# Reading the down weights of an expert in place, by a register, instead of from a copy

## The chip, the cores and the metric

The kernel runs on one NeuronCore of one Trainium2 chip. The metric is the device time of one execution in microseconds (us), the median of several executions. Five engines take part, each with its own instruction stream: TensorE (PE in the profile; PEld is its loading of weights, PEldq its sequencer), VectorE (DVE; DVEq its sequencer), ScalarE (ACT), GpSimd (POOL) and SyncE (SP), which here only issues DMAs. They meet at semaphores.

## The reference

`x` holds 32 x 64 = 2048 tokens of 128 numbers. Four blocks follow one another, each added to `x` with a gate: an attention with 16 heads, a mixture of experts, an mLSTM cell and a quantised feed-forward. The change lies in the second:

```
logits = xf @ Wr;  probs = softmax(logits);  topk_p, topk_i = top_k(probs, 2)
shared = new_gelu(xf @ Wfc_s + bfc_s) @ Wproj_s + bproj_s
for e in range(8):
    h = new_gelu(xf @ Wfc[e] + bfc[e]) @ Wproj[e] + bproj[e]
    routed = routed + h * gate[:, e:e + 1]
```

`Wfc[e]` is 128 x 512 (the up weights) and `Wproj[e]` 512 x 128 (the down weights), all float32. `gate` is zero but for the two experts of a token.

## The kernel before, in words

Only the two chosen experts of a token are computed. Each token's row is scattered by indirect DMA into the table `slots_x` in DRAM, sorted by expert, and read back as `xs`: NS = 39 slot tiles of 128 rows, each of which belongs to one expert. Which one is known only at run time; VectorE writes the numbers of the 39 experts into `tile_i`.

All weights lie in SBUF from early on, in `w_all`: 8 experts and the shared one, W_ALL = 1156 float32 a partition for each (512 up, 512 down, 4 bias, 128 bias of the result). Since an instruction's address is fixed unless a register gives it, VectorE reads the number of the tile's expert into a register (`value_load`, L1153) and copies the whole record of that expert into one of three buffers `w_now` (L1156). All other engines read `w_now` at fixed addresses.

The order of the work is written out by hand, engine by engine; semaphores alone hold the engines together. For slot tile j:

- `transpose_slots(j)`: TensorE transposes `xs` (L986); `slots_transposed(j)`: VectorE copies the result to `xsT` (L1161).
- `up_slots(j)`: four products of `w_now` and `xsT` (L993). TensorE waits for `xsT`, for the copy of the weights and for the Gelu of tile j-2.
- ScalarE's four Gelu instructions (L922), 128 columns each, write `hs`.
- `down_slots(j)`: four products of `hs` and the down weights (L1003). TensorE waits for the Gelu of tile j and for the result of tile j-2.
- `result(j)`: VectorE adds the bias and writes `xs` (L1167); GpSimd sends the rows to `tokens_y` by indirect DMA (L896).

TensorE's loop runs, for each j, transpose j+2, up j+1, down j:

```
            for j in range(NS):
                if j + 2 < NS:
                    transpose_slots(j + 2)
                if j + 1 < NS:
                    up_slots(j + 1)
                down_slots(j)
```

VectorE's loop runs, for each j, `slots_transposed(j+2)`, `result(j)`, `weights_of(j+3)`. The weights of tiles 0 to 2 are copied ahead of the loop, while the slot rows are still on their way from DRAM. The helper `ge` (L75) issues a wait. A wait that doesn't fit on the instruction after it becomes an instruction of its own, EVENT_SEMAPHORE, which the engine's sequencer carries out. When the last result is in DRAM, SyncE reads the table back and the mLSTM stage begins.

Of the kernel before, what the change touches and what calls it, by code (L numbers as in the profile page):

```python
# [27 lines left out]
P = 128  # L28
NB, S, D = 32, 64, 128
# [8 lines left out]
E, HID = 8, 512  # L38
NC = HID // P
# [1 line left out]
NBLK = TOK // BLK  # L41
TB = BLK // P
NS = 2 * T + E - 1
W_UP, W_DN, W_B, W_BP = 0, HID, 2 * HID, 2 * HID + NC
W_ALL = W_BP + D
ROW, TO, SECOND = D + 2, D, D + 1
NOWHERE = 1.0e6
H1, DH = 4, 32
# [23 lines left out]
def ge(eng, sem, value):  # L72

    if value > 0:
        eng.wait_ge(sem, value)  # L75
# [43 lines left out]
def flamingo(nc, x, ctx_d, mask, g_xattn, g_ffn, wq, bq, wk, bk, wv, bv, wo, bo,  # L119
             wfc_s, bfc_s, wproj_s, bproj_s, wr, wfc, bfc, wproj, bproj,  # L120
             ig_w, ig_b, fg_w, fg_b, onorm, w1, conv_w, conv_b, w2, out):
    with ExitStack() as ctx:
        def sb(name, shape, dt=F32):
            return ctx.enter_context(nc.sbuf_tensor(name, shape, dt))
# [25 lines left out]

        b.w_all = sb("w_all", [P, E + 1, W_ALL])
        b.bfc_rows = sb("bfc_rows", [(E + 1) * NC, P])
# [32 lines left out]
        b.ones_bf = sb("ones_bf", [65, P], BF16)  # L185
        clear_semaphores(nc, b)
        experts(nc, b)
        clear_semaphores(nc, b)
        mlstm(nc, b)
# [598 lines left out]
def experts(nc, b):  # L788
# [9 lines left out]
    with ExitStack() as ctx:  # L798
        def sb(name, shape, dt=F32):
            return ctx.enter_context(nc.sbuf_tensor(name, shape, dt))  # L800

        s = Semaphores()
# [6 lines left out]
        bank, X, lg, ident, tg, w_all, gate, rank, earlier = (  # L809
            b.bank, b.X, b.lg, b.ident, b.tg, b.w_all, b.gate, b.rank, b.earlier)  # L810
# [20 lines left out]
        tile_i = sb("tile_i", [P, NS], I32)  # L831
# [2 lines left out]
        h = sb("h", [P, 2, NC, BLK])  # L834
        xs = sb("xs", [P, NS, ROW])
        xsT = sb("xsT", [P, 3, P])
        w_now = sb("w_now", [P, 3, W_ALL])
        hs = sb("hs", [P, 2, NC, P])
        to_f = sb("to_f", [P, NS])
        to_i = sb("to_i", [P, NS], U32)  # L840
# [3 lines left out]
        @block.sync  # L844
        def _(sp):

            sp.wait_ge(s.scattered, 16 * 2 * T)
            xd = b.slots_x.rearrange("(t p) d -> p t d", p=P)
            for i in range(4):
                r = slice(CUTS[i], CUTS[i + 1])  # L850
                sp.dma_start(xs[:, r, :], xd[:, r, :]).then_inc(x_in[i], 16)

            sp.wait_ge(s.y_out, 16 * NS)
            yd = b.tokens_y.rearrange("(t p k) d -> k p t d", p=P, k=2)
            for g in range(4):
                r = slice(4 * g, 4 * g + 4)
                for k, to in enumerate(tokens_results(b)):
                    sp.dma_start(to[:, r, :], yd[k][:, r, :]).then_inc(b.back_in[g], 16)
# [67 lines left out]
        @block.tensor  # L926
        def _(pe):
            pe.wait_ge(b.shared_in, 80)
            nbt = (E + 1) * NC
            pe.transpose(bank[5][:, 0:nbt], b.bfc_rows[:, :], ident[0:nbt, 0:nbt]).then_inc(s.bT_mm, 1)  # L930

            def up(i):

                for c in range(NC):
                    ge(pe, s.gelu, NC * (i - 1) + c + 1)
                    pe.matmul(bank[c][:, :], w_all[:, E, W_UP + P * c:W_UP + P * c + P], b.xT2[:, BLK * i:BLK * i + BLK],
                              start=True, stop=True).then_inc(s.up_mm, 1)

            def down(i):
                pe.wait_ge(s.gelu, NC * i + NC)  # L940
                ge(pe, s.upd, NBLK + i - 1 if i >= 2 else 0)
                for t in range(TB):
                    for c in range(NC):
                        mm = pe.matmul(bank[6 + i % 2][:, D * t:D * t + D], h[:, i % 2, c, P * t:P * t + P],
                                       w_all[:, E, W_DN + D * c:W_DN + D * c + D], start=c == 0, stop=c == NC - 1)
                mm.then_inc(s.dn_mm, 1)

            def count():


                pe.wait_ge(s.consts, 3)
                pe.wait_ge(s.bT, 1)
                pe.wait_ge(s.sel, 2)
                pe.matmul(bank[5][:, 0:E * T], before[:, :], sel[:, :, :], start=True, stop=False)
                pe.wait_ge(s.count, 4)
                pe.matmul(bank[5][:, 0:E * T], b.ones[:, :], cnt[:, 0, :, LAG - 1:LAG + T - 1], start=False, stop=True)
                pe.matmul(bank[4][:, 0:E], b.ones[:, :], cnt[:, 0, :, LAG + T - 1], start=True, stop=True)
                pe.matmul(bank[4][:, E:E + NS], b.ones[:, :], before[:, 0:NS], start=True, stop=True)
                pe.matmul(bank[4][:, E + NS:E + NS + T], before[:, :], b.ones[:, 0:T], start=True, stop=True).then_inc(s.count_mm, 1)

            count()
            up(0)
            up(1)
            down(0)
            for i in range(1, NBLK):
                if i + 1 < NBLK:
                    up(i + 1)
                down(i)

            pe.wait_ge(s.w_sum, 2)  # L970
            pe.wait_ge(s.tiles, 1)
            pe.matmul(bank[4][:, 0:2], b.ones[:, :], b.w_sum[:, :], start=True, stop=True).then_inc(s.total_mm, 1)


            pe.wait_ge(s.prep, 1)
            pe.wait_ge(s.slots, 1)
            for t in range(T):
                mm = pe.matmul(bank[5][:, 2 * H1 * t:2 * H1 * (t + 1)], b.ctxT[:, P * t:P * t + P],
                               wkv[:, :, :].rearrange("p i h -> p (i h)"), start=True, stop=True)
            mm.then_inc(s.gate_mm, 1)  # L980

            def transpose_slots(j):
                if j in CUTS:
                    pe.wait_ge(x_in[CUTS.index(j)], 16)
                ge(pe, s.xs_copy, j - 1)
                pe.transpose(bank[j % 2][:, 0:P], xs[:, j, 0:D], ident[:, :]).then_inc(s.xs_mm, 1)  # L986

            def up_slots(j):
                pe.wait_ge(s.xs_copy, j + 1)
                pe.wait_ge(s.w_copy, j + 1)  # L990
                ge(pe, s.s_gelu, j - 1)
                for c in range(NC):
                    mm = pe.matmul(bank[2 + j % 2][:, P * c:P * c + P], w_now[:, j % 3, W_UP + P * c:W_UP + P * c + P], xsT[:, j % 3, :],  # L993
                                   start=True, stop=True)
                mm.then_inc(s.s_up, 1)

            def down_slots(j):
                pe.wait_ge(s.s_gelu, j + 1)
                ge(pe, s.y, j - 1)
                if j < 2:  # L1000
                    pe.wait_ge(s.upd, 2 * NBLK)
                for c in range(NC):
                    mm = pe.matmul(bank[6 + j % 2][:, 0:D], hs[:, j % 2, c, :], w_now[:, j % 3, W_DN + D * c:W_DN + D * c + D],  # L1003
                                   start=c == 0, stop=c == NC - 1)
                mm.then_inc(s.s_dn, 1)

            pe.wait_ge(s.gelu, NC * NBLK)
            transpose_slots(0)
            transpose_slots(1)
            up_slots(0)  # L1010
# [7 lines that stand above are left out]
        @block.vector  # L1018
        def _(dve):
# [132 lines left out]
            def weights_of(j):  # L1152
                e = dve.value_load(tile_i[0:1, j:j + 1], min_val=0, max_val=E - 1)  # L1153
                ge(dve, s.s_dn, j - 2)
                ge(dve, s.y, j - 2)
                dve.tensor_scalar_mul(w_now[:, j % 3, :], w_all[:, bass.ds(e, 1), :].rearrange("p a n -> p (a n)"), 1.0).then_inc(s.w_copy, 1)  # L1156

            def slots_transposed(j):
                dve.wait_ge(s.xs_mm, j + 1)
# [12 lines left out]
            for j in range(3):  # L1172
                weights_of(j)
# [11 lines left out]
            for j in range(NS):  # L1185
                if j + 2 < NS:
                    slots_transposed(j + 2)
                if j == 2:
                    destinations()
                result(j)  # L1190
                if j + 3 < NS:
                    weights_of(j + 3)
# [572 lines left out]
```

## Time and profile before

| | |
|---|---|
| median of 3 runs | 436.78 us |
| runs | 435.87, 436.78, 441.4 us |
| span of the profiled execution, first to last instruction | 434.7 us |
| PE busy over the span | 320.7 us (74%) |
| DVE busy | 305.3 us (70%) |
| ACT busy | 216.4 us (50%) |
| POOL busy | 215.1 us (49%) |
| L993 and L1003, products of the slot tiles | 45.0 and 41.3 us of PE |
| L1156, copies of the weights | 29.9 us of DVE, 39 times 767 ns |

Of the profiled execution the page gives the span, 434.7 us; no other time of it is given, and the span lies 2.1 us under the median of the runs. The busy shares are means over stages that have different limits. The slot tiles take the stretch from about 198 to 280 us.

### The profile page before, as it was taken

The numbers are of one execution on the slowest core, as the hardware profiler recorded it, in microseconds if no ns is written. First come the engines' busy times: TensorE is split into PE (matmuls) and PEld (weight loads), VectorE is DVE, ScalarE is ACT, GpSimd is POOL, SyncE is SP. The second block draws the span as 40 slices with busy tenths as digits, with TensorE's granted clock in tenths as the row PEclk, the third lists the DMA queues.
The fourth block names the chain that finished last, engine by engine and source line by source line (L and its number), as shares of the span: only waits on it lengthen the run. The fifth ranks groups of instructions, "written<-read, shape, count | busy, mean of one in ns | idle before, by whom it ended". The sixth has DMA issues, their size and how long they took to land. (4 is left out here: it accounts for less than half of the span.)

```text
span 434.7 us, 7701 instructions
## 1 busy us (share of the span) xinstructions
PE 320.7 (74%) x2421; PEld 234.0 (54%) x2421; DVE 305.3 (70%) x870; ACT 216.4 (50%) x565; POOL 215.1 (49%) x267
## 2 busy tenths in 40 slices
PE   4668897787862999407999999605599804889994
PEld 3345465554541578406999999504556603444552
DVE  3589999997897994702666666349425868887786
ACT  2778977877440445003555556305668806422220
POOL 5266878766753477760566767516004776000000
PEclk9889999998995699756999999955589956899998
DMA  9999400000000011119000110070000000000001
GB/s 163 284 337 239 87 2 2 1 2 2 2 2 0 1 45 56 49 49 239 30 31 31 34 31 32 16 193 1 0 2 3 0 0 2 2 2 24 1 25 50
DMA packets 38403, 22.50 MB, mean 52 GB/s; under 512 B 8738, under 2 KB 36042, under 8 KB 38362
## 3 DMA queue, kind: packets, MB, share of 16 engines
q1 hardware_dynamic: 35658, 17.57, 17.0%
q0 software_dynamic: 2272, 4.24, 3.0%
q8 instruction: 20, 0.33, 0.3%
q10 hardware_dynamic: 432, 0.20, 0.2%
q14 instruction: 21, 0.17, 0.1%
HBM read 14.12 MB, written 8.33 MB: 52 GB/s over the span
## 5 line engine op out<-in xcount | busy, mean ns | idle before, releaser
L922 ACT ACTIVATE hs<-bank,w_now 128x128 f32<-128x128 f32 x156 | 44.6, 368 | 61.2 <-PE bank L993 61.2
L896 POOL DMA_INDIRECT tokens_y<-xs,to_i x39 | 50.6, 1297 | 36.4 <-issue 19.1
L348 POOL TENSOR_TENSOR pr<-sc,smx 128x512 f32<-128x512 f32 x32 | 33.4, 1045 | 29.4 <-DVE smx L683 29.4
L1619 PE MATMUL bank<-f_w1T,f_xs 128*128 128x512 f32 x96 | 45.9, 616 | 1.8 <-ACT f_xs L1575 1.8
L551 PE MATMUL bank<-k,q 128*128 128x512 f32 x64 | 37.5, 672 | 11.4 <-ACT k L422 9.6
L993 PE MATMUL bank<-xsT,w_now 128*128 128x128 f32 x312 | 45.0, 289 | 0.5 <-DVE xsT L1161 0.5
L1156 DVE TENSOR_SCALAR w_now<-w_all 128x1156 f32 x39 | 29.9, 767 | 20.3 <-DVE xs L1167 19.3
L1003 PE MATMUL bank<-w_now,hs 128*128 128x128 f32 x312 | 41.3, 275 | 0.3 <-ACT hs L922 0.3
L993 PEld LDWEIGHTS bank<-xsT,w_now 128*128 128x128 f32 x312 | 39.5, 198 | 3.4 <-DVE xsT L1161 1.7
L889 POOL DMA_INDIRECT slots_x<-x2n,slot_i x32 | 33.5, 1048 | 14.6 <-issue 9.4
L1003 PEld LDWEIGHTS bank<-w_now,hs 128*128 128x128 f32 x312 | 38.0, 192 | 0.5 <-ACT hs L922 0.5
L353 POOL TENSOR_TENSOR pr<-pr,rec 128x512 f32<-128x512 f32 x32 | 34.3, 1076 | 0.0
L422 ACT ACTIVATE k<-bank,bias_k,pair 128x256 f32<-128x256 f32 x64 | 32.5, 573 | 0.2
L1590 ACT ACTIVATE f_hs<-bank 128x512 f32<-128x512 f32 x16 | 9.6, 597 | 39.8 <-PE bank L1620 39.8
L1619 PEld LDWEIGHTS bank<-f_w1T,f_xs 128*128 128x128 f32 x96 | 17.7, 197 | 18.6 <-issue 18.6
L679 DVE SCALAR_TENSOR_TENSOR sc<-bank,maskf 128x512 f32<-128x512 f32 x32 | 21.6, 676 | 7.9 <-PE bank L551 6.6
L433 ACT ACTIVATE pt<-bank 128x512 f32<-128x512 f32 x32 | 19.2, 599 | 13.5 <-PE bank L569 13.4
L986 PE MATMUL bank<-ident,xs 128*128 128x128 f32 x39 | 10.9, 285 | 20.0 <-DMA xs<-slots_x 20.0
L569 PEld LDWEIGHTS bank<-ident,pr 128*128 128x128 f32 x128 | 16.3, 148 | 15.2 <-issue 10.2
L437 ACT ACTIVATE pr<-pr 128x512 f32<-128x512 f32 x32 | 20.4, 636 | 7.5 <-POOL pr L348 7.2
L683 DVE TENSOR_REDUCE smx<-sc 128x8 f32<-128x512 f32 x32 | 22.0, 686 | 1.1
L1161 DVE COPY xsT<-bank 128x128 f32<-128x128 f32 x39 | 11.0, 285 | 15.9 <-PE bank L986 15.9
(290 smaller groups left out, 739.7 us busy)
## 6 DMA issues: line engine op xcount, KB each, us to landing
slots_x<-empty SPq DMA_DIRECT2D x3, 845.0 KB, 12.7
xs<-slots_x SPq DMA_DIRECT2D x3, 780.0 KB, 8.6
w_all<-in_L_ffn_Wfc SPq DMA_DIRECT2D x8, 256.0 KB, 6.1
w_all<-in_L_ffn_Wproj SPq DMA_DIRECT2D x8, 256.0 KB, 5.9
X<-in_x SPq DMA_DIRECT2D x4, 256.0 KB, 4.2
ctx_tok<-in_ctx SPq DMA_DIRECT2D x4, 256.0 KB, 4.7
mask_i<-in_mask_BxSxS_ik SPq DMA_DIRECT2D x2, 512.0 KB, 7.0
xT<-tokens_y SPq DMA_DIRECT2D x4, 256.0 KB, 4.6
```

The source lines that it names most:

```text
L348: pool.tensor_tensor(pr[:, u % 2, bi, :, :], sc[:, bi, :, :], smx[:, bi, :].unsqueeze(2).to_broadcast([P, NJ, S]), ALU.subtract).then_inc( ...
L353: pool.tensor_tensor(pr[:, u % 2, bi, :, :], pr[:, u % 2, bi, :, :], rec[:, u % 2, NJ * bi:NJ * bi + NJ].unsqueeze(2).to_broadcast([P, NJ, ...
L422: act.activation(k8[:, u % 2, i, :], bank[0][:, UT:2 * UT], ACT.Identity, bias=bias_k[:, i:i + 1], scale=pair[:, i:i + 1]).then_inc(s.qk, 1)
L551: pe.matmul(bank[4 + bi][:, :].rearrange("p (i k) -> p i k", k=S), q2[:, u % 2, bi, :], k8[:, u % 2, :, S * bi:S * bi + S], start=True, st ...
L683: dve.tensor_reduce(smx[:, bi, :], sc[:, bi, :, :], AX_X, ALU.max).then_inc(s.smax, 1)
L889: pool.indirect_dma_start(b.slots_x, bass.IndirectOffsetOnAxis(ap=slot_i[:, t, k:k + 1], axis=0), b.x2n[:, t, :], None).then_inc(s.scatter ...
L896: pool.indirect_dma_start(b.tokens_y, bass.IndirectOffsetOnAxis(ap=to_i[:, j:j + 1], axis=0), xs[:, j, 0:D], None, bounds_check=2 * TOK - ...
L922: mm = act.activation(hs[:, j % 2, c, :], bank[2 + j % 2][:, P * c:P * c + P], ACT.Gelu_apprx_tanh, bias=w_now[:, j % 3, W_B + c:W_B + c + 1])
L993: mm = pe.matmul(bank[2 + j % 2][:, P * c:P * c + P], w_now[:, j % 3, W_UP + P * c:W_UP + P * c + P], xsT[:, j % 3, :], start=True, stop=True)
L1003: mm = pe.matmul(bank[6 + j % 2][:, 0:D], hs[:, j % 2, c, :], w_now[:, j % 3, W_DN + D * c:W_DN + D * c + D], start=c == 0, stop=c == NC - 1)
L1156: dve.tensor_scalar_mul(w_now[:, j % 3, :], w_all[:, bass.ds(e, 1), :].rearrange("p a n -> p (a n)"), 1.0).then_inc(s.w_copy, 1)
L1619: pe.matmul(bank[t % 2][:, :], xs[:, tap, P * t:P * t + P], w1T[:, tap, :], start=tap == 0, stop=False)
```

## The change

`w_all` gets another order of its columns: up weights, biases, bias of the result, down weights. VectorE's copy stops ahead of the down weights: 644 columns in place of 1156, and `w_now` shrinks to that. TensorE reads the expert's number into a register of its own in `down_slots`, after that function's waits, and the four products of L1003 take the down weights from `w_all` at an address that the register gives. Ahead of the first transpose TensorE also waits for `tile_i` and for the DMAs of the experts' weights.

```diff
-W_UP, W_DN, W_B, W_BP = 0, HID, 2 * HID, 2 * HID + NC
-W_ALL = W_BP + D
+W_UP, W_B, W_BP = 0, HID, HID + NC
+W_DN = W_BP + D
+W_ALL = W_DN + HID
...
-        w_now = sb("w_now", [P, 3, W_ALL])
+        w_now = sb("w_now", [P, 3, W_DN])
...
                 if j < 2:
                     pe.wait_ge(s.upd, 2 * NBLK)
+                e = pe.value_load(tile_i[0:1, j:j + 1], min_val=0, max_val=E - 1)
                 for c in range(NC):
-                    mm = pe.matmul(bank[6 + j % 2][:, 0:D], hs[:, j % 2, c, :], w_now[:, j % 3, W_DN + D * c:W_DN + D * c + D],
+                    mm = pe.matmul(bank[6 + j % 2][:, 0:D], hs[:, j % 2, c, :],
+                                   w_all[:, bass.ds(e, 1), W_DN + D * c:W_DN + D * c + D].rearrange("p a n -> p (a n)"),
                                    start=c == 0, stop=c == NC - 1)
                 mm.then_inc(s.s_dn, 1)
 
             pe.wait_ge(s.gelu, NC * NBLK)
+            pe.wait_ge(s.tile_no, 1)
+            pe.wait_ge(b.experts_in, 16 * (2 * E + 1))
...
-                dve.tensor_scalar_mul(w_now[:, j % 3, :], w_all[:, bass.ds(e, 1), :].rearrange("p a n -> p (a n)"), 1.0).then_inc(s.w_copy, 1)
+                dve.tensor_scalar_mul(w_now[:, j % 3, :], w_all[:, bass.ds(e, 1), 0:W_DN].rearrange("p a n -> p (a n)"), 1.0).then_inc(s.w_copy, 1)
```

TensorE's instructions of one turn in the middle of the loop, before (transpose, up, down, and the next turn's transpose and up; x4 stands for the four products of a tile):

```order
L986 MATMUL bank1<-ident,xs 128x128
L993 MATMUL bank2<-xsT,w_now 128x128 x4
L1003 MATMUL bank7<-w_now,hs 128x128 x4
L986 MATMUL bank0<-ident,xs 128x128
L993 MATMUL bank3<-xsT,w_now 128x128 x4
```

The same place of TensorE now (line numbers of the changed file; ISA is an instruction on registers):

```order
L987 MATMUL bank1<-ident,xs 128x128
L994 MATMUL bank2<-xsT,w_now 128x128 x4
L1003 TENSOR_LOAD tile_i
L1003 ISA x2
L1005 ISA
L1005 MATMUL bank7<-w_all,hs 128x128
```

Three more pairs of ISA and MATMUL of L1005 follow. Between the up products and the first down product of a tile there now stand a load from SBUF into a register and three register instructions, and one more register instruction ahead of each further product.

VectorE's instructions of one turn, before:

```order
L1161 COPY xsT<-bank0 128x128
L1167 TENSOR_TENSOR xs<-bank6,w_now 128x128
L1153 TENSOR_LOAD tile_i
L1153 ISA x2
L1156 ISA
L1156 TENSOR_SCALAR w_now<-w_all 128x1156
```

The same place of VectorE now:

```order
L1166 COPY xsT<-bank0 128x128
L1172 TENSOR_TENSOR xs<-bank6,w_now 128x128
L1158 TENSOR_LOAD tile_i
L1158 ISA x2
L1161 ISA
L1161 TENSOR_SCALAR w_now<-w_all 128x644
```

The order is the same and VectorE keeps its own load; only the width of the copy changes.

## Rows read from the trace of the kernel before

**Rows 1.** Busy time by engine from 220.4 to 275.5 us, with PEclk.

```profile
core 0: us, PE busy (x) PEld busy (x) DVE busy (x) ACT busy (x) POOL busy (x), PEclk, DMA share, GB/s
...
220.40:275.50 55.10, 55.10 (x477) 53.43 (x475) 35.12 (x84) 32.06 (x114) 38.61 (x29) 1.00 0.10 32
```

**Rows 2.** Timeline of two turns: start us, duration us, engine, line, tiles.

```profile
230.21 0.97 PEld L993 LDWEIGHTS bank<-xsT,w_now 128*128 128x128 f32 x8
...
231.91 0.28 DVE L1161 COPY xsT<-bank 128x128 f32<-128x128 f32 x1
...
232.25 0.97 PEld L993 LDWEIGHTS bank<-xsT,w_now 128*128 128x128 f32 x8
...
232.30 0.29 DVE L1167 TENSOR_TENSOR xs<-bank,w_now 128x128 f32<-128x128 f32 x1
233.12 0.76 DVE L1156 TENSOR_SCALAR w_now<-w_all 128x1156 f32 x1 [0.53 <-DVE xs L1167]
233.14 0.97 PEld L1003 LDWEIGHTS bank<-w_now,hs 128*128 128x128 f32 x8
...
233.45 1.15 ACT L922 ACTIVATE hs<-bank,w_now 128x128 f32<-128x128 f32 x4 [0.90 <-PE bank L993]
233.80 0.28 DVE L1161 COPY xsT<-bank 128x128 f32<-128x128 f32 x1
234.03 0.14 PEld L986 LDWEIGHTS bank<-ident,xs 128*128 128x128 f32 x1
...
234.14 0.97 PEld L993 LDWEIGHTS bank<-xsT,w_now 128*128 128x128 f32 x8
```

**Rows 3.** First and last regular up product (tiles 2 and 38), from two timelines.

```profile
203.93 0.41 PEld L993 LDWEIGHTS bank<-xsT,w_now 128*128 128x128 f32 x3
...
275.51 0.97 PEld L993 LDWEIGHTS bank<-xsT,w_now 128*128 128x128 f32 x8 [0.17 <-DVE xsT L1161]
```

**Rows 4.** VectorE's copies and 512-column instructions by shape: busy us, mean ns.

```profile
L1156 DVE TENSOR_SCALAR w_now<-w_all 128x1156 f32 x3 | 2.3, 764 | 1.0 <-issue 0.8
...
L1114 DVE TENSOR_SCALAR tern<-tern 128x512 f32<-128x512 f32 x2 | 0.9, 464 | 0.1
```

**Rows 5.** Register instructions of VectorE's sequencer, L1153 and L1156: ns min/median/max.

```profile
L1153 DVEq TENSOR_LOAD <-tile_i x39: 299/304/559, 181.8 to 273.7; - x39
L1153 DVEq FUSED_REGOPS  x39: 190/190/212, 182.4 to 274.0; - x39
L1153 DVEq SEQ_ASSERT  x39: 23/23/35, 182.6 to 274.2; - x39
...
L1156 DVEq FUSED_REGOPS  x39: 57/57/65, 182.7 to 274.4; - x39
```

**Rows 6.** The first three copies of weights, timeline of VectorE, one by one.

```profile
182.83 0.76 DVE L1156 TENSOR_SCALAR w_now<-w_all 128x1156 f32 x1 [0.84 <-issue]
...
183.72 0.76 DVE L1156 TENSOR_SCALAR w_now<-w_all 128x1156 f32 x1
...
184.47 0.76 DVE L1156 TENSOR_SCALAR w_now<-w_all 128x1156 f32 x1
```

**Rows 7.** Gelu and first weight load of the down products, tiles 0 and 38.

```profile
201.41 1.14 ACT L922 ACTIVATE hs<-bank,w_now 128x128 f32<-128x128 f32 x4 [29.34 <-PE bank L993]
...
202.88 1.02 PEld L1003 LDWEIGHTS bank<-w_now,hs 128*128 128x128 f32 x8
...
276.70 1.14 ACT L922 ACTIVATE hs<-bank,w_now 128x128 f32<-128x128 f32 x4 [0.89 <-PE bank L993]
...
277.90 0.97 PEld L1003 LDWEIGHTS bank<-w_now,hs 128*128 128x128 f32 x8 [0.53 <-ACT hs L922]
```

**Rows 8.** Wait instructions of the sequencers of TensorE and VectorE, 220 to 276 us.

```profile
L75 PEldq EVENT_SEMAPHORE  x61: 51/51/1311, 218.9 to 275.9; - x61
...
L75 DVEq EVENT_SEMAPHORE  x56: 21/21/21, 221.1 to 274.5; - x56
```

**Rows 9.** GpSimd's sending of results, 220.4 to 275.5 us.

```profile
L896 POOL DMA_INDIRECT tokens_y<-xs,to_i x29 | 39.9, 1377 | 17.3 <-issue 16.5 <-DVE xs L1167 0.8
```

## Prediction

> **What bounds the kernel now.** I first read the busy time by stage. From 220.4 to 275.5 us, where the slot tiles run, PE is busy for the whole 55.10 us at a granted clock of 1.00, DVE for 35.12 and ACT for 32.06 [rows 1]. That looks like TensorE and nothing else, but the ends of matmuls are modelled and overlap, so I read the starts in the timeline next. In the second turn [rows 2] the up products start at 232.25, the down products at 233.14 (0.89 later), the next transpose at 234.03 (0.89) and the next up products at 234.14 (0.11): without a hole TensorE needs 1.89 us a tile. The turn before took 232.25 - 230.21 = 2.04. There the up products began 0.05 after the copy to `xsT` had ended (231.91 + 0.28 = 232.19). Two turns make 3.93, a mean of 1.97, and the extra 0.15 in every second turn is a wait for VectorE. Its chain is: result at 232.30, weights at 233.12, `xsT` at 233.80, next up products at 234.14 [rows 2]. Over the stretch, tile 2 starts at 203.93 and tile 38 at 275.51 [rows 3], 71.58 us for 36 turns, or 1.99 each.
>
> So two chains are nearly equal: TensorE's own 1.89, and 1.97 through VectorE's copy of the weights. The other wait that matters is Gelu to down products. Gelu ends at 233.45 + 1.15 = 234.60, 2.35 after its up products began [rows 2]; the down products that read it come one up stage after 234.14, at 234.14 + 0.89 = 235.03. That slack of 0.4 us is what the change spends.
>
> **The change part by part.** The narrower copy: 1156 columns take 764 ns and 512 columns of the same kind of instruction 464 [rows 4], that is 0.47 ns a column, so 644 columns take about 464 + 132 x 0.47 = 526 ns and the copy is 0.24 us shorter. VectorE's chain of two turns falls from 3.93 to 3.69, or 1.85 a turn, under TensorE's 1.89. If nothing else changed, a turn would cost 1.89: 36 x 1.89 = 68.0 in place of 71.6, a gain of 3.5 us. This is all that the copy can give, for 39 x 0.24 = 9.4 us of VectorE's time; the rest was beside TensorE's work. The copies of tiles 0 to 2 end at 184.47 + 0.76 = 185.2, while the Gelu of tile 0 starts at 201.41 ([rows 6, 7]): they are off the path and their narrowing gives nothing.
>
> The register on TensorE: the trace shows no such load there, so I bound it by VectorE's, which is the same sequence of instructions. Its pieces are 304 + 190 + 23 + 57 = 574 ns [rows 5] with holes between them. Two copies that wait for nothing but their register start 184.47 - 183.72 = 0.75 apart [rows 6], which contains the whole sequence once; in the loop it is 233.12 - 232.30 = 0.82 from the start of the result to the start of the copy, one wait instruction included [rows 2]. The waits view puts that hole of 0.53 down to the result ("DVE xs L1167"), but the result is over at 232.59; it is the register work that ends last. The sequence runs on while the engine's earlier work is still going: the load after the copy at 182.83 is done with its register work in time for a start at 183.72, with the copy itself taking 0.76 of those 0.89.
>
> On TensorE the sequence stands behind the wait for Gelu, so it cannot start early. Without a register the down products start 277.90 - (276.70 + 1.14) = 0.06 after Gelu where nothing else holds them [rows 7]. Call q the time from Gelu's end to the down products: it was 0.06 at the least, and now is 0.06 plus one sequence. I take q = 0.82 (0.06 with the middle of 0.75 and 0.82, rounded up for TensorE's own wait instruction of 0.05 against VectorE's 0.02, [rows 8]). The bounds are 0.6, if TensorE's sequencer is a fifth faster than VectorE's in everything, and 1.2, if each of some five instructions costs 0.08 more there.
>
> The rule of the Trainium skill on sequencers (Advanced Engine Details and Errata, Sequencer and Instruction Queues, Clock Domains) speaks for the lower end: TensorE's sequencer is said to run at 1.2 GHz and VectorE's at 0.96. By it, as an estimate, the sequence would take 0.8 of VectorE's, q would be 0.67 and the sum 3 us less. The one instruction that both sequencers carry out here is slower on TensorE, 51 against 21 ns [rows 8], so I don't scale.
>
> The new loop: up products of a tile, 2.35 to the end of its Gelu, q, then 1.00 from the down products to the up products two turns on (0.89 and 0.11, [rows 2]). Two turns take 2.35 + q + 1.00 = 3.35 + q, because a down stage that starts late gives the next Gelu that much more time: half the delay comes back. With q = 0.82 a turn takes 2.085. 36 turns are 75.1 in place of 71.6: +3.5. At the start Gelu of tile 0 ends at 201.41 + 1.14 = 202.55 and the down products follow 0.33 later, now q: +0.5. At the end 0.06 becomes q: +0.76. Sum **+4.7 us** (0.1 of q is worth 2.0 us; the change breaks even at q = 0.58). VectorE's chain isn't late in this loop: from the down products at 233.14 its result, copy and `xsT` end at the earliest about 2.8 later, while TensorE asks for them after 2.085 + 1.00 = 3.09.
>
> The register instruction ahead of each further product: 57 ns [rows 5] and the holes around it some 50 to 70, about 0.13 against the 0.89 / 4 = 0.22 that a product takes; I take nothing, since the sequencer gets ahead again. Upper end: 0.30 a product, +5 us (rival three). The new waits ahead of the first transpose: the experts' numbers and weights were there for VectorE's copies at 182.83 [rows 6], before the slot rows; two instructions of 0.05, nothing. GpSimd needs 1.38 a tile [rows 9] and stays hidden. The clock stays at 1.00, as a hole of 0.2 a turn is of the kind already there. The new order of columns in `w_all` moves no DMA.
>
> 434.7 + 4.7 = 439.4 us of span; with the 2.1 us by which the span lies under the median, **441.5 us**.
>
> **The rivals.** *One: the register work is hidden and the copy's gain shows.* If the sequence fitted into the slack of 0.4 us, a turn would be TensorE's 1.89: -3.5 + 0.5 at the two ends, 433.8 us. For it: half of the sequence need not depend on Gelu. Against it: it stands behind the wait in program order, and every one of VectorE's 39 takes 0.57 at the least [rows 5].
>
> *Two: TensorE pays far more, clearly slower.* The place is the hole between the up and the down products. If the load had to wait until TensorE's earlier products are through, the full 0.77 would stand in every turn, 1.89 + 0.77 = 2.66: 36 x 0.67 = +24 with 1.3 at the ends, 462 us. A sequencer slower by 51/21 = 2.4 in everything [rows 8] ends in the same place: q = 0.06 + 2.4 x 0.77 = 1.9, +4.7 + 20 x 1.08 = +26. It decides against the kernel by over 2% from q = 1.02 on. For it: the 51 ns. Against it: on VectorE the sequence doesn't wait for the engine, and TensorE's wait instructions run while products are under way (61 in 55 us in which PE never stops, [rows 1, 8]).
>
> *Three: the sequencer paces the down products.* At 0.30 a product in place of 0.22 the stage grows by 0.3 a tile, of which half comes back as above: 36 x 0.15 = 5.4 more, 447 us. For it: four register instructions that each take 57 ns plus holes, and products whose address comes from a register, which the trace doesn't show. Against it: the copy with such an address starts right behind its register instruction.
> The Trainium skill (TensorE: Matmul & The Clock Gate, Part 2, decode and dispatch) puts a matmul that is decoded in microcode at about 62 ns, one decoded by hardware at none; with two matmuls to a float32 product that would be, as an estimate, 0.13 + 0.12 = 0.25 a product, and a part of this rival.
>
> **How the numbers follow.** The likeliest case is q between 0.6 and 1.0, 437 to 445 us: 0.50. Rival one 0.08. Rival three or a q from 1.0 to 1.3, 445 to 452: 0.24. Rival two, 452 to 465: 0.18. The range runs from 437.0 (q = 0.6) to 452 and leaves out rival two and most of rival one. A measurement of this kernel tells about 2%, 8.7 us, from no change. Faster by that much has no mechanism here, since the copy's whole gain is 3.5: 0.02. Slower by it needs q over 1.02, or 0.9 with paced products: rival two and about three quarters of the case above it, 0.36. Within 2%: 0.62.
>
> **What would show it.** In the changed kernel TENSOR_LOAD and its register work on TensorE's sequencer should start some 0.05 after Gelu's end and last about 0.75; the down products should start 0.8 after Gelu, the up products no longer right behind `xsT`; the copies should take about 526 ns; turns should take a mean of 2.08. A turn of 1.89 would show rival one, a hole of 0.7 in every turn after the last up product rival two, weight loads of the down products at over 0.11 apart rival three. I am wrong if the sequence on TensorE has another length than on VectorE, or if a wait that I take as met, such as that for the weights, is not.

## The result, and the profile after

The changed kernel took 445.27 us (median of 4 runs, 443.55 to 448.93) against 436.47 us of the kernel before in the same session (4 runs): a ratio of 1.0169, 95% interval 1.0094 to 1.0245. A ratio is estimated from the single runs, without the few in a slower state of the chip (two of the four of e5_twice), and isn't the quotient of the two medians, here 1.020. The forecast was 441.5, with 437 to 452 as its range. Repeated later with 12 runs against 29 of the kernel before, the ratio was 1.0098 (1.0052 to 1.0145). So in whole runs the changed kernel is about 1% slower, and the 8.8 us between the medians of the first session hold something more. The profiled execution of the changed kernel spans 443.5 us, 8.8 more than before.

Where they lie is read from landmarks. At the end of each stage all engines meet at a barrier, and SP's DRAIN marks it. First the kernel before: end of the attention stage (the first of three), first up products of tile 0, end of the experts' stage. Columns of the first and last line: ns min/median/max, first and last start in us.

```profile
L89 SPq DRAIN  x3: 7/7/7, 137.1 to 358.7; - x3
...
199.30 1.78 PEld L993 LDWEIGHTS bank<-xsT,w_now 128*128 128x128 f32 x8 [0.57 <-DVE xsT L1161]
...
L89 SPq DRAIN  x1: 7/7/7, 287.8 to 287.8; - x1
```

The same landmarks of the changed kernel, with the up products of tiles 2 and 38 that answer to [rows 3]:

```profile
L90 SPq DRAIN  x1: 7/7/7, 141.2 to 141.2; - x1
...
202.76 1.78 PEld L994 LDWEIGHTS bank<-xsT,w_now 128*128 128x128 f32 x8 [0.57 <-DVE xsT L1166]
...
208.53 0.97 PEld L994 LDWEIGHTS bank<-xsT,w_now 128*128 128x128 f32 x8
...
283.23 0.86 PEld L994 LDWEIGHTS bank<-xsT,w_now 128*128 128x128 f32 x7
...
L90 SPq DRAIN  x1: 7/7/7, 296.2 to 296.2; - x1
```

| stretch | before us | after us | difference |
|---|---|---|---|
| attention stage, same code | 137.1 | 141.2 | +4.1 |
| to the up products of tile 0 | 62.2 | 61.6 | -0.6 |
| tile 0 to tile 2 | 4.63 | 5.77 | +1.1 |
| tile 2 to tile 38, 36 turns | 71.58 | 74.70 | +3.1 |
| to the end of the stage | 12.3 | 13.0 | +0.7 |
| the two later stages | 146.9 | 147.3 | +0.4 |

The experts' stage is 4.3 us longer (150.7 to 155.0), where the forecast had put 4.7. Another 4.1 lie in the attention stage, whose code the change doesn't touch; the experiments come back to it.

In the middle of the loop the timeline of the changed kernel now reads (start us, duration us, engine, line, tiles), as answer to [rows 2]:

```profile
231.36 0.97 PEld L994 LDWEIGHTS bank<-xsT,w_now 128*128 128x128 f32 x8
...
232.50 0.97 PEld L1005 LDWEIGHTS bank<-w_all,hs 128*128 128x128 f32 x8 [0.16 <-issue]
...
232.56 1.14 ACT L923 ACTIVATE hs<-bank,w_now 128x128 f32<-128x128 f32 x4 [0.87 <-PE bank L994]
...
232.79 0.28 DVE L1166 COPY xsT<-bank 128x128 f32<-128x128 f32 x1
...
233.49 0.97 PEld L994 LDWEIGHTS bank<-xsT,w_now 128*128 128x128 f32 x8
...
234.50 0.97 PEld L1005 LDWEIGHTS bank<-w_all,hs 128*128 128x128 f32 x8
...
235.50 0.64 PEld L994 LDWEIGHTS bank<-xsT,w_now 128*128 128x128 f32 x5
```

Gelu ends at 232.56 + 1.14 = 233.70 and the down products start at 234.50, 0.80 later; the median of tiles 12 to 37 is 0.79. The two turns take 2.13 and 2.01 us, a mean of 2.07. `xsT` is ready at 232.79 + 0.28 = 233.07, and the up products start only at 233.49: VectorE is no longer last. The engine view alone would mislead again, since PE is busy for 53.88 of 54.00 us in this stretch at a clock of 1.00; the hole of 0.16 ahead of the down products is seen in PEld, whose times aren't modelled ends:

```profile
core 0: us, PE busy (x) PEld busy (x) DVE busy (x) ACT busy (x) POOL busy (x), PEclk, DMA share, GB/s
...
230.00:284.00 54.00, 53.88 (x444) 51.22 (x443) 25.75 (x78) 29.73 (x104) 28.89 (x26) 1.00 0.10 31
```

The register instructions are there on TensorE's sequencer now, answering to [rows 5]; the first three lines are one down stage of this window, the fourth all of them:

```profile
L1003 PEldq TENSOR_LOAD <-tile_i x1: 299/299/299, 233.7 to 233.7; - x1
L1003 PEldq FUSED_REGOPS  x1: 151/151/151, 234.1 to 234.1; - x1
L1003 PEldq SEQ_ASSERT  x1: 18/18/18, 234.3 to 234.3; - x1
...
L1003 PEldq TENSOR_LOAD <-tile_i x39: 297/300/489, 206.1 to 285.6; - x39
...
L1005 PEldq FUSED_REGOPS  x156: 46/46/60, 206.9 to 286.7; - x156
```

The load starts as Gelu ends (233.7), while the up products of 233.49 are under way. And the copies, answering to [rows 4] (busy us, mean ns, idle before):

```profile
L1161 DVE TENSOR_SCALAR w_now<-w_all 128x644 f32 x39 | 19.4, 497 | 21.0 <-DVE xs L1172 19.7
```

### The profile page after: what moved, and what is told of

It is laid out like the page before. It is cut to its first block and busy times, and to the rows that moved or that the text cites. A ratio compares the mean times of both kernels' runs of the same rounds, so it can differ in the third digit from the quotient of the medians.

```text
span 443.5 us, 7975 instructions
## 1 busy us (share of the span) xinstructions
PE 328.9 (74%) x2421; PEld 238.2 (54%) x2421; DVE 295.1 (67%) x870; ACT 217.1 (49%) x565; POOL 205.9 (46%) x267
## 5 line engine op out<-in xcount | busy, mean ns | idle before, releaser
L897 POOL DMA_INDIRECT tokens_y<-xs,to_i x39 | 42.3, 1085 | 49.5 <-DVE xs L1172 48.3
L552 PE MATMUL bank<-k,q 128*128 128x512 f32 x64 | 39.8, 710 | 12.5 <-ACT k L423 9.6
L1005 PE MATMUL bank<-w_all,hs 128*128 x312 | 44.9, 287 | 1.8 <-ACT hs L923 0.8
L994 PE MATMUL bank<-xsT,w_now 128*128 128x128 f32 x312 | 43.1, 283 | 0.2 <-DVE xsT L1166 0.2
L1005 PEld LDWEIGHTS bank<-w_all,hs 128*128 128x128 f32 x312 | 38.3, 193 | 6.0 <-issue 5.1
L1161 DVE TENSOR_SCALAR w_now<-w_all 128x644 f32 x39 | 19.4, 497 | 21.0 <-DVE xs L1172 19.7
L1172 DVE TENSOR_TENSOR xs<-bank,w_now 128x128 f32<-128x128 f32 x39 | 11.4, 292 | 25.7 <-PE bank L1005 25.7
```

Of the source, the lines that this page charges most:

```text
L552: pe.matmul(bank[4 + bi][:, :].rearrange("p (i k) -> p i k", k=S), q2[:, u % 2, bi, :], k8[:, u % 2, :, S * bi:S * bi + S], start=True, st ...
L897: pool.indirect_dma_start(b.tokens_y, bass.IndirectOffsetOnAxis(ap=to_i[:, j:j + 1], axis=0), xs[:, j, 0:D], None, bounds_check=2 * TOK - ...
```

## Experiments

**The theory:** the loss in the slot tiles is the register work behind Gelu, in a loop of two turns that takes 3.35 us and q; the narrower copy gives a little back; the attention stage differs by chance. **The rivals:** something in the change slows the attention stage; the parts simply add; a delay is paid in full. The ratios are to the kernel before, run on the same chip in the same session (29 runs; median 441.59 us with the first four kernels, 440.06 with the others).

The edits shown are to the changed kernel.

**e1_layout**, the new order of columns and the two new waits ahead of the first transpose, without the register and the narrow copy:

```diff
-        w_now = sb("w_now", [P, 3, W_DN])
+        w_now = sb("w_now", [P, 3, W_ALL])
...
-                e = pe.value_load(tile_i[0:1, j:j + 1], min_val=0, max_val=E - 1)
...
-                                   w_all[:, bass.ds(e, 1), W_DN + D * c:W_DN + D * c + D].rearrange("p a n -> p (a n)"),
+                                   w_now[:, j % 3, W_DN + D * c:W_DN + D * c + D],
...
-                dve.tensor_scalar_mul(w_now[:, j % 3, :], w_all[:, bass.ds(e, 1), 0:W_DN].rearrange("p a n -> p (a n)"), 1.0).then_inc(s.w_copy, 1)
+                dve.tensor_scalar_mul(w_now[:, j % 3, :], w_all[:, bass.ds(e, 1), :].rearrange("p a n -> p (a n)"), 1.0).then_inc(s.w_copy, 1)
```

> Only the new order of the columns of w_all: VectorE copies all 1156 columns again and TensorE reads the down weights from the copy, without a register. Theory (the loss in the slot tiles is the register work behind Gelu, and the 4 us that the changed kernel lost in the attention stage, whose code is the same, are a matter of when the clock falls): as before, 435 to 438 us, a mean turn of 1.97 to 1.99 us, and the attention stage ends anywhere between 137 and 141 us. Rival (the new column order, or the place of something in memory, makes the attention stage slower): 440 to 441 us, attention ends at about 141.

Measured: 440.77 us (12 runs, 436.6 to 445.01), ratio 0.9982 (0.9937 to 1.0028). The mean turn from tile 12 on is 1.97 us. In its profile the attention stage ended at 140.6 us and the experts' stage took 151.0. By its bare median this is the rival's figure; but the kernel before itself had a median of 441.59 here, and against it the column order and the two waits cost nothing, within half a per cent. The figures of the expectation had been made on 436.5 us for before.

**e2_fixed**, the narrow copy without a register:

```diff
-                e = pe.value_load(tile_i[0:1, j:j + 1], min_val=0, max_val=E - 1)
...
-                                   w_all[:, bass.ds(e, 1), W_DN + D * c:W_DN + D * c + D].rearrange("p a n -> p (a n)"),
+                                   w_all[:, 0, W_DN + D * c:W_DN + D * c + D],
```

> The narrow copy alone: TensorE reads the down weights of expert 0 in place for every tile, at a fixed address (this leaves out the choice of the expert's down weights), so no register work stands on TensorE. Theory: the copy of about 500 ns takes VectorE's chain out of the loop, turns of 1.89 us, 3.5 us under before, 432 to 434 us. Rival (VectorE's copy never was on the path): turns stay at 1.97, 435 to 437 us.

Measured: 438.0 us (12 runs, 435.91 to 441.17), ratio 0.9936 (0.9896 to 0.9976). Its up products of tiles 2 and 38:

```profile
206.69 0.41 PEld L994 LDWEIGHTS bank<-xsT,w_now 128*128 128x128 f32 x3
...
275.73 0.41 PEld L994 LDWEIGHTS bank<-xsT,w_now 128*128 128x128 f32 x3
```

69.04 us for 36 turns, 2.5 less than before; from tile 12 on 1.89 each. The copy was on the path and its gain is real, but 2.5 us and not 3.5, as among the first turns some stay longer: tiles 4 to 8 take a mean of 2.12 each here, 2.16 before. The absolute times of the expectation missed for the same reason as above.

**e3_wide**, the register with the wide copy:

```diff
-        w_now = sb("w_now", [P, 3, W_DN])
+        w_now = sb("w_now", [P, 3, W_ALL])
...
-                dve.tensor_scalar_mul(w_now[:, j % 3, :], w_all[:, bass.ds(e, 1), 0:W_DN].rearrange("p a n -> p (a n)"), 1.0).then_inc(s.w_copy, 1)
+                dve.tensor_scalar_mul(w_now[:, j % 3, :], w_all[:, bass.ds(e, 1), :].rearrange("p a n -> p (a n)"), 1.0).then_inc(s.w_copy, 1)
```

> The register alone: TensorE reads the down weights in place by the register, VectorE still copies all 1156 columns. Theory: the loop through Gelu and the register (3.35 + 0.79 in two turns, 2.07 a turn) is longer than VectorE's (1.97), so the wide copy is hidden and the time is that of the changed kernel within 1 us. Rival (the parts add): the 3.5 us that the narrow copy gives are lost on top, 448 to 449 us against 445.

Measured: 446.24 us (6 runs, 442.94 to 447.97), ratio 1.0115 (1.0048 to 1.0182).

```profile
207.16 0.41 PEld L994 LDWEIGHTS bank<-xsT,w_now 128*128 128x128 f32 x3
...
282.46 0.30 PEld L994 LDWEIGHTS bank<-xsT,w_now 128*128 128x128 f32 x2
```

75.30 us against 74.70 of the changed kernel: 0.6 more, not 2.5 or 3.5. The parts don't add. Behind the longer loop the shorter copy buys next to nothing.

**e4_ahead**, the load ahead of the waits:

```diff
+                e = pe.value_load(tile_i[0:1, j:j + 1], min_val=0, max_val=E - 1)
                 pe.wait_ge(s.s_gelu, j + 1)
                 ge(pe, s.y, j - 1)
                 if j < 2:
                     pe.wait_ge(s.upd, 2 * NBLK)
-                e = pe.value_load(tile_i[0:1, j:j + 1], min_val=0, max_val=E - 1)
```

> The changed kernel with the load of the register moved ahead of the waits of the down products, so that only the register instruction of each product (46 to 60 ns) stands behind Gelu. Theory: the sequencer does the load while the up products run, the down products start about 0.2 us after Gelu, turns of 1.89 us, 433 to 435 us, less than both kernels. Rival (the sequencer's work itself is the limit, or a load waits until the queue is empty): turns stay at 2.07, 443 to 446 us.

Measured: 436.43 us (12 runs, 435.2 to 438.44), ratio 0.9901 (0.9865 to 0.9937): about 1% faster than the kernel before, and faster than the changed one. Tiles 2 and 38, and one Gelu with the down products that read it:

```profile
203.69 0.30 PEld L994 LDWEIGHTS bank<-xsT,w_now 128*128 128x128 f32 x2
...
239.88 1.14 ACT L923 ACTIVATE hs<-bank,w_now 128x128 f32<-128x128 f32 x4 [0.75 <-PE bank L994]
...
241.46 0.97 PEld L1005 LDWEIGHTS bank<-w_all,hs 128*128 128x128 f32 x8
...
272.71 0.30 PEld L994 LDWEIGHTS bank<-xsT,w_now 128*128 128x128 f32 x2
```

36 turns take 69.02 us, as in e2_fixed, with 39 loads on TensorE's sequencer and a register instruction ahead of each of 156 products. So the register work isn't dear; its place behind Gelu is. Gelu ends at 241.02 and the down products start at 241.46, when TensorE is through with the products ahead of them: the wait for Gelu no longer counts. The 0.2 us that the expectation named is therefore not seen, except at tile 38, where nothing else holds them: 0.15. The experts' stage takes 148.2 us, 2.5 less than before and 6.8 less than in the changed kernel. The ratio, 4.4 us of 441.59, holds more than that: in the profile the attention stage is at its short end, 137.0.

**after_again**, the changed kernel unaltered:

> The changed kernel once more, unaltered. Theory: the slot tiles take 2.07 us a turn again and the experts' stage, from the end of the attention stage to its own, 155 us against 150.7 of before; the end of the attention stage falls near 137 or near 141 us by chance, so that over many runs the kernel is 4 to 5 us slower than before, a ratio of 1.010 to 1.012. Rival (the 4 us in the attention stage belong to the change): the attention stage ends at 141 us and the ratio stays at 1.017 or more.

Measured: 445.04 us (12 runs, 439.86 to 446.32), ratio 1.0098 (1.0052 to 1.0145). Its profile repeats the first: turns of 2.07 us, the attention stage to 141.1, the experts' stage 154.5 us long. The ratio is the theory's; the attention stage at 141 in this profile too is what the rival named.

**before_again**, the kernel before unaltered:

> The kernel before once more, unaltered. Theory: the experts' stage takes 150.7 us again with turns of 1.97 us, while the attention stage ends near 137 or near 141 us by chance. Rival: the attention stage of this kernel always ends near 137 us.

Measured: 441.05 us (8 runs, 436.41 to 443.13), ratio 1.0016 (0.9955 to 1.0076). Its eight runs lie in two groups, 436.4 to 437.1 (three) and 440.4 to 443.1 (five), with nothing changed. The one that was profiled, 436.68, shows the attention stage to 137.3 us and turns of 1.97.

**e5_twice**, the number loaded twice:

```diff
                 e = pe.value_load(tile_i[0:1, j:j + 1], min_val=0, max_val=E - 1)
+                e = pe.value_load(tile_i[0:1, j:j + 1], min_val=0, max_val=E - 1)
```

> The changed kernel with the expert's number loaded twice in a row behind the waits of each down stage. Theory: q, from the end of Gelu to the down products, goes from 0.79 to about 1.43 us; since a late down stage gives the next Gelu the same time, half of it shows in a turn, 2.39 us, and the time is 12 to 13 us over the changed kernel's. Rival (the delay is paid in full in every turn): turns of 2.7 us, 24 to 25 us more.

Measured: 459.85 us (4 runs, 453.75 to 461.88), ratio 1.0388 (1.0272 to 1.0504), 2.9% or 12.8 us of 440.06 over the changed kernel's 1.0098. The profiled execution is the longest of the four, 461.88 us. One Gelu and its down products, and tiles 2 and 38:

```profile
209.60 0.55 PEld L994 LDWEIGHTS bank<-xsT,w_now 128*128 128x128 f32 x2
...
250.16 1.14 ACT L923 ACTIVATE hs<-bank,w_now 128x128 f32<-128x128 f32 x4 [1.46 <-PE bank L994]
...
252.74 0.97 PEld L1006 LDWEIGHTS bank<-w_all,hs 128*128 128x128 f32 x8 [0.61 <-issue]
...
296.83 0.30 PEld L994 LDWEIGHTS bank<-xsT,w_now 128*128 128x128 f32 x2
```

q is 252.74 - 251.30 = 1.44, and 36 turns take 87.23 us, 12.5 more than in the changed kernel; from tile 12 on a turn is 2.39. q grew by 0.65 and a turn by 0.32: half of the delay comes back, as the loop of two turns says. A full payment would be 23 us.

**e6_ahead_wide**, e4_ahead with the wide copy:

```diff
-        w_now = sb("w_now", [P, 3, W_DN])
+        w_now = sb("w_now", [P, 3, W_ALL])
...
-                dve.tensor_scalar_mul(w_now[:, j % 3, :], w_all[:, bass.ds(e, 1), 0:W_DN].rearrange("p a n -> p (a n)"), 1.0).then_inc(s.w_copy, 1)
+                dve.tensor_scalar_mul(w_now[:, j % 3, :], w_all[:, bass.ds(e, 1), :].rearrange("p a n -> p (a n)"), 1.0).then_inc(s.w_copy, 1)
```

> The load moved ahead of the waits as in the kernel e4_ahead, but with VectorE copying all 1156 columns again. Theory: with the register work off the path, VectorE's chain is last again, turns of 1.97 us and the time of before within 1 us. Rival (the gain of e4_ahead lies in reading the down weights in place, not in the shorter copy): turns of 1.89 us, 3 to 4 us under before.

Measured: 441.76 us (12 runs, 437.53 to 444.12), ratio 1.0064 (1.0022 to 1.0107). From tile 12 on a turn takes 1.98 us, 36 turns 72.00 against 71.58 before: the gain of e4_ahead is the shorter copy's. The ratio is over the 1 us that was expected. The experts' stage of its profile is 0.8 us longer than before. Part of that is the load: it stands behind the up products' wait for `xsT`, and where they wait it starts with them (both at 241.2 in one turn of this trace), so that the down products follow 0.95 after the up products and not 0.89. Where the other 2 us lie is open, and they may be a matter of the attention stage as well.

**The attention stage.** The same 6.8 us of it, first in the kernel before, then in the changed kernel (columns as above, the granted clock third from the end):

```profile
116.00:122.80 6.80, 5.13 (x79) 3.38 (x77) 5.72 (x11) 4.34 (x10) 5.21 (x8) 1.00 0.01 2
```

```profile
116.00:122.80 6.80, 6.16 (x40) 3.91 (x41) 3.28 (x10) 2.26 (x7) 4.00 (x5) 0.50 0.01 2
```

At half the granted clock (0.50, the level of 1.2 GHz) TensorE gets 40 matmuls done there and not 79 (of a mix that isn't quite the same, as the stage is some us later by then), and VectorE, ScalarE and GpSimd are busy for less of it. Over the whole stage, the scores' matmuls have a mean of 672 ns before and 710 after:

```profile
L551 PE MATMUL bank<-k,q 128*128 128x512 f32 x64 | 37.5, 672 | 11.4 <-ACT k L422 9.6 <-DVE lg L706 1.9
```

```profile
L552 PE MATMUL bank<-k,q 128*128 128x512 f32 x64 | 39.8, 710 | 12.5 <-ACT k L423 9.6 <-DVE lg L707 3.0
```

Where the stage falls behind can be read from loads that both kernels carry out. Three weight loads of the scores in the kernel before, then the same three in the changed kernel:

```profile
60.11 0.30 PEld L551 LDWEIGHTS bank<-k,q 128*128 128x128 f32 x2 [0.44 <-issue]
...
69.61 0.41 PEld L551 LDWEIGHTS bank<-k,q 128*128 128x128 f32 x2
...
110.59 0.30 PEld L551 LDWEIGHTS bank<-k,q 128*128 128x128 f32 x2
```

```profile
61.52 0.50 PEld L552 LDWEIGHTS bank<-k,q 128*128 128x128 f32 x2 [1.54 <-ACT k L423]
...
72.54 0.41 PEld L552 LDWEIGHTS bank<-k,q 128*128 128x128 f32 x2
...
111.96 0.30 PEld L552 LDWEIGHTS bank<-k,q 128*128 128x128 f32 x2
```

The changed kernel is 1.41 us late at the first, 2.93 at the second, 1.37 at the third and 4.1 at the end of the stage. Between the first and the second lies a stretch in which its clock alone is at 0.50, between the second and the third one in which that of the kernel before alone is (the changed kernel, then the kernel before):

```profile
61.40:64.80 3.40, 3.25 (x22) 1.81 (x22) 2.52 (x9) 1.32 (x3) 2.95 (x4) 0.50 0.02 5
```

```profile
100.60:104.00 3.40, 3.40 (x26) 1.80 (x25) 1.99 (x5) 1.29 (x3) 2.87 (x5) 0.50 0.02 5
```

After the third comes the stretch from 116.0, shown above. From 65 to 100 us, with both clocks at 1.00, the delay stays: it is 2.92 at the load of 66.90 us of the kernel before and 2.93 at that of 96.40. Not every such stretch counts: the clock of the kernel before is also at 0.50 from 52.8 to 56.2 us, and that loss is gone by 60.11, since the changed kernel's TensorE has to wait for ScalarE there. So 2.7 of the 4.1 us go by where the clock is low, and not by how much of the time it is: its mean over the stage is 0.93 before and 0.92 in the changed kernel. The first 1.4 us are there before 36 us, 1.07 of them by 21 us with the changed kernel's clock at 1.00, and their cause stays open, as does why the clock falls in other places.

Over ten profiles with the same attention code the stage ended near 137 us in four (137.1, 137.3, 137.0 and 137.9: before, before_again, e4_ahead, e6_ahead_wide) and at 140.0 to 141.4 in the other six. The column order, the narrow copy and the register are on both sides, in e4_ahead all three of them at 137.0, so none of them forces it. That the unaltered kernel before makes two groups of times 4 to 6 us apart fits it. Whether a change shifts how often each comes up, these runs don't settle. The times of e4_ahead all lie near that of its profile with the short stage, and 12 of the changed kernel's 16 runs took 443.5 us or more, like its two profiles with the long one, so the ratios of whole runs may hold some of this stage. The two later stages vary as well, from 146.4 us (e6_ahead_wide) to 149.3 (e5_twice).

## Why the prediction was right, and where it was off

**The copy.** 526 ns were worked out, 497 measured. It was on the path, and e2_fixed shows what it gives alone: 2.5 us over 36 turns where 3.5 were put, and a ratio of 0.9936. The mean of 1.99 before held the turns of tiles 4 to 8, which wait for other things and in e2_fixed still do. The VectorE chain that the prediction lists, up to 234.14, is that of a turn without a hole; the wait is in the turn before, behind the `xsT` of 231.91 [rows 2].

**The register.** q was put at 0.82 and is 0.79. VectorE's sequence was the right row to take it from, with some luck in the size. The middle of 0.75 and 0.82 and 0.06 make 0.845 ahead of any rounding up, 0.5 us more in the sum. Four fifths of 0.75 to 0.82 and 0.06 make 0.66 to 0.72, and not the lower bound of 0.6. And the 0.75 between two copies [rows 6] is also the length of a copy, 0.76, so that row alone doesn't size the sequence; from the start of the load to the product it is 0.75 on TensorE (233.74 to 234.50). The sequence begins with Gelu's end, as said, and runs while the up products do, so that the rival of a drained queue fell. A TensorE slower by 51 to 21 didn't come either. The Trainium skill (Advanced Engine Details and Errata, Clock Domains) gives TensorE's sequencer 1.2 GHz and VectorE's 0.96; the trace agrees for the register instructions, 151 against 190 ns and 18 against 23, while the load from SBUF, the longest piece, takes 300 against 304. Scaling VectorE's whole sequence by 0.8 would have missed q by 0.12.

**The loop.** 2.085 a turn were forecast, 2.07 came; e5_twice confirms that half of a delay comes back, e3_wide that the wide copy would be hidden. 36 turns: +3.1 for +3.5.

**The ends.** +0.7 for +0.76 behind tile 38. At the start +1.1 for +0.5: the first load took 489 ns, q was 1.00 for tile 0, and its down products ran at the lower clock, 1.48 us for what took 1.02 [rows 7]. That last piece isn't the register's: in e3_wide, with the same load, they took 0.97.

**The products' own register instructions.** 46 to 60 ns each, and eight weight loads take 0.97 us in both kernels: nothing, as put. The third rival fell.

**The base: the step that failed.** The 434.7 us of span and the 2.1 us by which the span lies under the median took one profile and three runs as the kernel's time. The profile had the attention stage at its short end, and by their times two of the three runs; both profiles of the changed kernel had it at 141. So 445.27 lies 3.8 over the forecast although the experts' stage lost 4.3 and not 4.7. That it still falls inside the range is luck, as the range was made for q and has no term for the attention stage. As a ratio the forecast was 441.5/436.78 = 1.011; the first session gave 1.017, the longer one 1.0098. The spread of the runs shown, 435.87 to 441.4, was the sign: 5.5 us, more than the sum that was forecast, and the prediction didn't ask which stage it came from.

Rival one, the hidden register, was right about what could be had. It needed another place in the program: e4_ahead.

## What to carry to other kernels

Look at what a register load stands behind. Its 0.75 us were free ahead of the wait; behind it they cost 5.7 us in 36 turns (74.70 against 69.02). Put loads of run-time numbers ahead of the waits, where the sequencer here did them while the up products ran. Before a copy is shortened, find out whether its chain or another is last after it: here two were 0.08 us a turn apart. And when the runs of a kernel spread wider than the effect, find the stage in which they differ, and compare that of the change alone.

## What the runs showed of the hardware

A load of four bytes from SBUF into a register takes TensorE's sequencer 300 ns and VectorE's 304 (medians); with the register instructions after it, the first product that uses it starts 0.75 us after the start of the load. The load doesn't wait for matmuls in flight: it starts at 233.7 us, between the first and the last of the up products that began at 233.49. A register instruction ahead of each product (46 ns) is hidden: the eight weight loads of four products take 0.97 us with them and without. And a stage of the same code can take 137 us or 141, with 2.7 us of the difference lying where the granted clock of one run is at 0.50 and that of the other at 1.00, in kernels that differ elsewhere; the kernel before, run again unaltered, has times in two groups about as far apart.
